# First attention's output projection moved ahead of the series product; squarings computed in both orientations

### What is the reference?

```python
mu = jnp.mean(x, axis=-1, keepdims=True)
var = jnp.mean((x - mu) ** 2, axis=-1, keepdims=True)
xn = (x - mu) * jax.lax.rsqrt(var + EPS) * ln_gamma + ln_beta
abel_out = _gelu(xn @ abel_w + abel_b)
logits = xn @ moe_gate_w + moe_gate_b
topw, topi = jax.lax.top_k(logits, K)                    # K = 2 of E = 8
topw = jax.nn.softmax(topw, axis=-1)
w_dense = jnp.sum(jax.nn.one_hot(topi, E) * topw[..., None], axis=-2)
h = _gelu(jnp.einsum('bsd,edh->ebsh', xn, ew1) + eb1[:, None, None, :])
eo = jnp.einsum('ebsh,ehd->ebsd', h, ew2) + eb2[:, None, None, :]
moe_out = jnp.einsum('ebsd,bse->bsd', eo, w_dense)
for i in range(NROT):                                    # NROT = 3, gens are antisymmetric
    moe_out = moe_out @ expm(gens[i])
combined = jnp.concatenate([abel_out, moe_out], axis=-1)
gate = jax.nn.sigmoid(combined @ gc_w + gc_b)
mixed = abel_out * (1.0 - gate) + moe_out * gate
return residual + mixed
```

### What does the change do?

On TensorE the output projection of the first attention now follows its values directly; the series product (12 passes) comes behind it. Half of the next product (`mid` x `high`) moves from the end of the attention behind `up(0)` of the expert layer, and the three transposes of the series' sum behind `up(1)`. The squarings start at step 2 instead of 0. Squarings 1 and 2 compute both orientations by products (12 passes), as squaring 0 did already, where one orientation was computed (6 passes) and turned by three transposes. ScalarE copies the first orientation out of PSUM and VectorE the second. ScalarE instead of VectorE makes `xnT`, and copies the next keys and values after the first expert. On VectorE the two steps of the series (`series_eighth`, `series_sum`) move behind the layer norm, the second one between the gate's scores and the gate's weights.

```diff
--- before.py
+++ after.py
@@ -263,7 +263,7 @@
             "negF_ready", "w1_made", "stat_ready", "stat_half", "feat_ready", "mlp_ps", "mlp_ready", "logt_ready", "tinv_ready", "ein_ready")]
         gen_ps, gen2_ready, lift_ready, mid_ready, pw_summed, pw_turned, pw_ready, sq_ps, sq_ready = [sem(n) for n in (
             "gen_ps", "gen2_ready", "lift_ready", "mid_ready", "pw_summed", "pw_turned", "pw_ready", "sq_ps", "sq_ready")]
-        turn_ready = sem("turn_ready")
+        first_half = sem("first_half")
         high_summed, low_summed = sem("high_summed"), sem("low_summed")
         head_exp_ready, rstd_ps, rstd_row_ready, q_scaled = [sem(n) for n in (
             "head_exp_ready", "rstd_ps", "rstd_row_ready", "q_scaled")]
@@ -630,6 +630,12 @@
             def experts(m):
                 if m:
                     norm_turned([1, 3, 7][m])
+                else:
+                    act.wait_ge(xnT_ps, TURN[1])
+                    act.wait_ge(layer_made, GAMMA_MADE)
+                    act.wait_ge(params_loaded[1], 16)
+                    nc.scalar.activation(xnT[:, 1], bank[4][:, xnT_at], ACT.Identity, bias=par("ln_beta"),
+                                         scale=gammac[:]).then_inc(xnT_ready, 1)
 
                 def router():
                     act.wait_ge(gap_ready, m + 1)
@@ -662,14 +668,14 @@
                                                         ACT.Gelu, bias=expert(m, e)[:, bias_at + c:bias_at + c + 1])
                         last.then_inc(h_ready, 1)
                     if m == 0 and e == 0:
-                        squared_half(0, 0)
-                        squared_half(0, 1).then_inc(sq_ready, 1)
+                        keys_values(1, 2)
                         act.wait_ge(abel_ps, 1)
                         nc.scalar.activation(abel[:, 0], bank[5][:, 0:128], ACT.Gelu).then_inc(abel_ready, 1)
                     if m == 0 and e == 1:
-                        squared_half(1, 0).then_inc(turn_ready, 1)
-                    if m == 0 and e == 2:
-                        squared_half(1, 1).then_inc(sq_ready, 1)
+                        act.wait_ge(pw_turned, 1)
+                        copy(pw[:, 1], bank[7][:, 0:384].rearrange("p (g n) -> p g n", g=3)).then_inc(pw_ready, 1)
+                    if m == 0 and 2 <= e < SQUARINGS + 1:
+                        squared_half(e - 2, 0).then_inc(first_half, 1)
                     if m and e == 0:
                         router()
                     if m == 1 and 2 <= e < 5:
@@ -723,9 +729,6 @@
 
             act.preload_act_table(ACT.Exp)
             attention(0)
-            keys_values(1, 2)
-            act.wait_ge(pw_turned, 1)
-            copy(pw[:, 1], bank[7][:, 0:384].rearrange("p (g n) -> p g n", g=3)).then_inc(pw_ready, 1)
             experts(0)
             act.wait_ge(v3_ps, 1)
             copy(V3, bank[7][:]).then_inc(v3_ready, 1)
@@ -776,7 +779,6 @@
 
                     nc.vector.tensor_scalar(veps[:, 8:9], mv[:, 1, 1:2], EPS, None, ALU.add).then_inc(mv_ready, 1)
                     residual(0)
-                    series_sum()
                 if n in (2, 3, 4, 7):
 
                     nc.vector.tensor_scalar(xn[:, n], src, mv[:, n, 0:1], None, ALU.subtract).then_inc(xn_ready, 1)
@@ -813,15 +815,12 @@
                 nc.vector.scalar_tensor_tensor(pw[:, 0], bank[6][:, 0:384].rearrange("p (g n) -> p g n", g=3), X4 * FOURTH,
                                                pw[:, 0], ALU.mult, ALU.add).then_inc(pw_summed, 1)
 
-            def squared(k, a=0):
+            def squared(k):
 
                 power = pws[(k + 1) % 2]
                 if k < SQUARINGS - 1:
-                    dve.wait_ge(sq_ps, 2 * k + a + 1)
-                    last = nc.vector.tensor_copy(power[:, a], bank[6 + a][:, 0:384].rearrange("p (g n) -> p g n", g=3))
-                    if a == 0:
-                        last.then_inc(turn_ready, 1)
-                        return
+                    dve.wait_ge(sq_ps, 2 * k + 2)
+                    last = nc.vector.tensor_copy(power[:, 1], bank[7][:, 0:384].rearrange("p (g n) -> p g n", g=3))
                 else:
 
                     dve.wait_ge(sq_ps, 2 * k + 1)
@@ -875,8 +874,6 @@
                 dve.wait_ge(av_done, K + 1)
                 link(nc.vector.reciprocal(rinv[:], sums_at(K)))
                 nc.vector.tensor_tensor(oT[:, K], values_at(K), rinv[:], ALU.mult).then_inc(oT_ready, 1)
-                if K == 0:
-                    series_eighth()
                 dve.wait_ge(out_ps, K + 1)
 
             def residual(K):
@@ -971,12 +968,10 @@
             def experts(m):
                 layer_norm([1, 3, 7][m])
                 if m == 0:
-
-                    dve.wait_ge(xnT_ps, TURN[1])
-                    dve.wait_ge(layer_made, GAMMA_MADE)
-                    nc.vector.tensor_scalar(xnT[:, 1], bank[4][:, xnT_at], gammac[:], par("ln_beta"), ALU.mult,
-                                            ALU.add).then_inc(xnT_ready, 1)
+                    series_eighth()
                 gate_scores(m)
+                if m == 0:
+                    series_sum()
                 lag = LAG[1]
                 if m == 1:
 
@@ -1023,10 +1018,10 @@
                     if m == 1 and RING <= t < E:
                         gated(t)
 
-                    if m == 0 and 0 < e < 2 * SQUARINGS - 4:
-                        squared((e + 3) // 2, (e - 1) % 2)
-                    elif m == 0 and 0 < e < 2 * SQUARINGS - 2:
-                        rotation_step(e - (2 * SQUARINGS - 4))
+                    if m == 0 and e < SQUARINGS:
+                        squared(e)
+                    elif m == 0 and e < SQUARINGS + 2:
+                        rotation_step(e - SQUARINGS)
                     if e == 4 and m != 1:
 
                         dve.wait_ge(acc_done, ACC_BEFORE[m] + e + 1)
@@ -1391,8 +1386,6 @@
                     less_maxima(3)
                     for r in range(GR):
                         values(r)
-                    pe.wait_ge(lift_ready, 1)
-                    product(gen2, lift, 6).then_inc(gen_ps, 1)
                 else:
                     pe.wait_ge(q_ready, 4)
                     pe.wait_ge(km_ready, 5)
@@ -1423,8 +1416,8 @@
                 mm(out_of(K), oT[:, K], wo_by_tile[:, K], start=False, stop=True).then_inc(out_ps, 1)
                 if K == 0:
 
-                    pe.wait_ge(mid_ready, 1)
-                    product_half(mid, high, 6, 0).then_inc(gen_ps, 1)
+                    pe.wait_ge(lift_ready, 1)
+                    product(gen2, lift, 6).then_inc(gen_ps, 1)
 
             def causal(r):
 
@@ -1461,14 +1454,15 @@
                 product_half(left, right, ps, 0)
                 return product_half(left, right, ps, 1)
 
-            def squaring(k, halves=(0,)):
+            def squaring(k):
                 power = pws[k % 2]
                 if k:
+                    pe.wait_ge(first_half, k)
                     pe.wait_ge(sq_ready, k)
                 else:
                     pe.wait_ge(pw_ready, 1)
                 if k < SQUARINGS - 1:
-                    for a in halves:
+                    for a in range(2):
                         product_half(power, power, 6, a).then_inc(sq_ps, 1)
                 else:
 
@@ -1477,13 +1471,6 @@
                                   stop=True)
                     last.then_inc(sq_ps, 1)
 
-            def turned(k):
-
-                pe.wait_ge(turn_ready, k)
-                for i in range(3):
-                    last = nc.tensor.transpose(bank[7][:, 128 * i:128 * (i + 1)], pws[(k + 1) % 2][:, 0, i, :], ident)
-                last.then_inc(sq_ps, 1)
-
             def rotation_step(k):
 
                 pe.wait_ge(sq_ready, SQUARINGS + k)
@@ -1492,12 +1479,6 @@
 
             def experts(m):
                 n = [1, 3, 7][m]
-                if m == 0:
-
-                    pe.wait_ge(pw_summed, 1)
-                    for i in range(3):
-                        last = nc.tensor.transpose(bank[7][:, 128 * i:128 * (i + 1)], pw[:, 0, i, :], ident)
-                    last.then_inc(pw_turned, 1)
                 turn_norm(n)
                 if m:
                     if m == 1:
@@ -1529,6 +1510,8 @@
                     last.then_inc(up_ps, 1)
 
                 def down(e):
+                    if m == 0 and e == 0:
+                        pe.wait_ge(v_ready, 2)
                     if m == 0 and e == E - 1:
 
                         pe.wait_ge(sq_ready, SQUARINGS)
@@ -1573,12 +1556,18 @@
                         down(t - lag)
 
                     if m == 0 and t == 0:
-                        squaring(0, (0, 1))
                         abelian()
-                    elif m == 0 and t < 2 * SQUARINGS - 2:
-                        squaring((t + 1) // 2) if t % 2 else turned(t // 2)
-                    elif m == 0 and t < 2 * SQUARINGS:
-                        rotation_step(t - (2 * SQUARINGS - 2))
+                        pe.wait_ge(mid_ready, 1)
```

(10 more changed lines are left out.)

### Where does the old version spend its time?

The page is one execution under the profiler, slowest core; times in us unless marked ns, Lnnn a source line. Parts: engine busy times, 40 slices in busy tenths (PEclk is TensorE's granted clock), DMA queues, the critical chain, the costliest instruction groups (busy, mean ns, idle before and its releaser), DMA issues.

```text
span 122.1 us, 2809 instructions; the slowest of 8 cores (120.4 to 122.1 us)
## 1 busy us (share of the span) xinstructions
PE 112.6 (92%) x1057; PEld 99.9 (82%) x1057; DVE 71.5 (59%) x256; ACT 62.8 (51%) x184; POOL 27.1 (22%) x54
## 2 busy tenths in 40 slices
PE   6989997999999998999999989968889998999992
PEld 6878995999987897897799957657779987899991
DVE  1278386525667679435389884977864765332141
ACT  4026703784447899970077366832800443475650
POOL 5148918191003000100870006201001003000000
PEclk9999999999999999557999999999999999999999
DMA  3789999999999999400000000000000000000000
GB/s 46 138 201 194 253 265 324 369 334 330 333 341 331 316 315 323 205 16 0 0 0 5 3 0 3 5 0 0 0 0 5 0 0 0 0 5 3 0 0 24
DMA packets 4048, 14.31 MB, mean 117 GB/s; under 512 B 577, under 2 KB 1730, under 8 KB 3394
## 3 DMA queue, kind: packets, MB, share of 16 engines
q1 hardware_dynamic: 4034, 14.13, 37.6%
HBM read 14.06 MB, written 0.07 MB: 116 GB/s over the span
## 4 chain that ended last, share of the span: by engine, by line
PE 67%; DVE 14%; ACT 7%; issue 4%; DMA 4%; SPq 1%; POOLq 0%; POOL 0%; DVEq 0%
PE bank L1528 15%; PE bank L1545 12%; PE bank L1320 6%; PE bank L1441 5%; ACT hs L560 5%; PE bank L1455 4%; DMA params<-params_in 4%; PE bank L1286 2%; PE bank L1295 2%; PE bank L1369 2%; DVE negmb L867 2%; PE bank L1307 1%; ACT L565 1%; PE bank L1250 1%; PE bank L1423 1%
## 5 line engine op out<-in xcount | busy, mean ns | idle before, releaser
L1528 PE MATMUL bank<-xnT,moe 128*128 128x128 f32 x160 | 21.8, 278 | 0.3 <-DVE xnT L788 0.3
L1441 PE MATMUL bank<-ones 128*128 128x128 f32 x140 | 20.9, 295 | 1.1 <-POOL ones L403 1.1
L1441 PEld LDWEIGHTS bank<-ones 128*128 128x128 f32 x140 | 19.3, 212 | 1.1 <-POOL ones L403 1.1
L1528 PEld LDWEIGHTS bank<-xnT,moe 128*128 128x128 f32 x160 | 19.5, 192 | 0.7 <-DVE xnT L788 0.7
L661 ACT ACTIVATE hs<-bank,moe 128x128 f32<-128x128 f32 x48 | 13.9, 366 | 8.3 <-PE bank L1528 8.3
L1545 PE MATMUL bank<-moe,hs 128*128 128x128 f32 x120 | 16.6, 277 | 0.3 <-DVE hs L1061 0.3
L1545 PEld LDWEIGHTS bank<-moe,hs 128*128 128x128 f32 x120 | 14.8, 192 | 0.7 <-DVE acc L1017 0.4
L397 POOL TENSOR_TENSOR rstd<-veps,neghalf 128x1 f32<-128x1 f32 x7 | 3.9, 557 | 39.8 <-DVE veps L774 33.8
L1017 DVE SCALAR_TENSOR_TENSOR acc<-bank,wgt,acc 128x128 f32<-128x128 f32 x16 | 5.6, 350 | 10.2 <-PE bank L1545 10.1
L512 ACT ACTIVATE early<-bank 128x384 f32<-128x384 f32 (+2 forms) x10 | 4.7, 479 | 6.1 <-PE bank L1695 1.9
L1320 PE MATMUL bank<-Ex,Vz 128*32 128x128 f32 x96 | 6.7, 325 | 0.0
(11 more groups left out here) (329 smaller groups left out, 222.5 us busy)
## 6 DMA issues: line engine op xcount, KB each, us to landing
moe<-moe_in SPq DMA_DIRECT2D x4, 1028.0 KB, 17.0
moe<-moe_in SPq DMA_DIRECT2D x4, 768.0 KB, 17.7
moe<-moe_in SPq DMA_DIRECT2D x4, 514.0 KB, 12.0
params<-params_in SPq DMA_DIRECT2D x1, 1100.0 KB, 11.9
params<-params_in SPq DMA_DIRECT2D x1, 802.0 KB, 8.1
params<-params_in SPq DMA_DIRECT2D x1, 768.0 KB, 10.1
params<-params_in SPq DMA_DIRECT2D x1, 455.0 KB, 5.9
early<-gens_in SPq DMA_DIRECT2D x1, 384.0 KB, 5.0
```

Of the source, the lines that this page charges most:

```text
L1441: mm(bank[ps][:, 0:128], ones[:], ones[:], start=True, stop=True)
L1528: last = mm(up_at(m, e)[:, cols], expert(m, e)[:, cols], xnT[:, n], start=True, stop=True)
```

### What were the times without the change?

| what | value |
| --- | --- |
| measured time, median of 3 runs | 123.36 us (122.94 to 123.82) |
| profiled execution, its own time | 123.79 us |
| profiled execution, span of the slowest core (core 1) | 122.1 us |
| spans of the cores | 120.4 to 122.1 us |
| granted TensorE clock, mean of a core | 0.972 (core 1) to 1.000 (core 3) |
| busy share of the span: PE, PEld, DVE, ACT, POOL | 92%, 82%, 59%, 51%, 22% |
| chain that ended last, by engine | PE 67%, DVE 14%, ACT 7%, issue 4%, DMA 4% |
| `experts(0)`, router at 20.24 us to the end of its down products at 34.21 us | all pieces of the chain are PE |

### What was expected?

TensorE was taken to set the pace, each added pass or wait in the expert stage moving the end. Terms -1.0 + 1.7 + 0.3 + 0.6 gave +1.6 us, taken as +1.4: 124.8 us, range 123.7 to 125.7.

### Did it help?

Slower: a run takes 1.7% more time than it did.

The changed kernel takes 125.5 us (median, 125.4 to 126.15) beside 123.5 us for the kernel before on the same chip: ratio 1.0166, 95% interval 1.014 to 1.0192. It is 2.0 us slower.

What follows compares the result with a forecast made beforehand.

Steps and rivals of the forecast that it cites:

- norm and router earlier: Ahead of the expert layer: norm begins near 16.55 instead of 17.55 us, router near 19.25 instead of 20.24; -1.0 us.
- half product, three transposes moved in: Expert stage: takes over six series passes (0.67 us) and three transposes (0.33 us), both ahead of the norm before.
- second orientations of squarings 1 and 2: Expert stage: six passes (0.67 us) replace three transposes (0.33 us) in each of two squarings; 2 x 0.34 us more.
- new waits behind the series sum and the gate weights: Expert stage: VectorE's series sum holds the transposes about 0.3 us; later gate weights leave TensorE 0.6 us idle.
- the weights' wait may be partly absorbed: Expert stage: allowance, together with varying copy times, for taking +1.4 us instead of the summed +1.6 us.
- The other side: Expert stage: sum and weights in time, seven squaring steps instead of ten remove some 1 us of hidden stalls; near 123.0 us.

### Why was the prediction right, and which of its steps missed?

**In short.** Forecast were 124.8 us (123.7 to 125.7) and slower; measured are 125.5 us beside 123.5 us. The kernel became 2.0 us slower because the expert layer, in which TensorE has no slack, received 2.8 us of work and waits, while the earlier norm gave back only 0.9 us. The stretch from the attention's last reciprocal to the first product with the joined rotation went from 19.65 to 21.56 us, and nothing behind it made that up (the cores needed 85.0 us before and 85.2 us after from the new `x` on). By size: the waits for the series sum and the gate weights 0.86 us (taken away with all passes kept, the stretch fell from 21.56 to 20.70 us and the ratio to before from 1.0188 to 1.0113), the second orientations of two squarings 0.69 us (put alone into the kernel before, they took the stretch from 19.65 to 20.34 us, ratio 1.0076), and the rest, 1.91 - 0.86 - 0.69 = 0.36 us, is the early norm (-0.87) set against the half product and transposes that moved behind it (+1.04), with 0.2 us of other pieces.

**The sum, term by term.**

| term | forecast | measured |
| --- | --- | --- |
| norm and router earlier | -1.0 us | -0.87 us: the router starts 4.60 us behind the reciprocal, 5.47 before |
| half product, three transposes moved in | +1.0 us | 0.68 + 0.36 = +1.04 us |
| second orientations of squarings 1 and 2 | +0.67 us | +0.69 us |
| new waits behind the series sum and the gate weights | +0.9 us | +0.86 us |
| more, on other pieces | none | the rest to 1.91: 0.2 us |
| stretch | +1.6 us | +1.91 us |

The measured 0.2 us of other pieces is worked out from the chain: squaring 1 took 1.42 us where two halves take 2 x 0.67, and squaring 3 took 0.75 us where it took 0.69 before (0.14 together).

**The steps that missed.** The time came out 0.7 us over the point forecast and 0.2 us inside the range's upper end. From its sum of +1.6 us the prediction took off 0.2 us and forecast +1.4, "since the weights' wait may be partly absorbed". Nothing was absorbed: with the gate weights moved ahead of the series sum the stretch fell by 0.48 us, and with the transposes one step later as well by 0.86 us. In this stage, whose chain held TensorE alone, nothing was there to absorb a wait. The 0.2 us of other pieces had no term in the sum. The gain of the early norm was taken 0.13 us too large: the norm itself began 0.92 us earlier, and ScalarE's copy of the turned tile (0.46 us) takes longer than VectorE's did (0.41 us).

**The new waits.** The prediction said that the series sum on VectorE would follow the half product and hold the transposes for 0.3 us, and that the gate weights behind it would hold TensorE for 0.6 us. The trace of the kernel after has PEld waits (waits of TensorE's weight load) of 0.4 us for the sum and 0.5 us for the weights: the half product ends at 21.77 us, the weights come at 23.67, and TensorE starts turning them at 23.73. Between these it has only 1.23 us of work (two up products of 0.45 and the transposes of 0.33). The Trainium skill, Perfetto Trace Analysis, section Optimization Strategies, advises when the matmul engine idles to "optimize those engines that are blocking the critical path to keep the matmul engine going"; the two reorderings that did so here (the gate weights ahead of the sum, the sum's transposes one step later) took 0.86 us off the stretch, with not one pass fewer.

**What the early norm is worth.** With only the series product put back ahead of the output projection, the router started 0.92 us later and, on the one core whose granted clock stayed at 1.00, the stretch grew by 0.93 us. (On the other seven the clock fell behind the longer wait, and the kernel took 130.37 us; see the last section.) So the move does what it was forecast to do. It cannot win by itself, because TensorE's passes are not fewer: the half product and the transposes (1.04 us), which ran ahead of the router while the norm was made, now stand behind it. Seen over the whole stretch, moving work gains only idle time that it fills.

**The other side.** The strongest way to a faster kernel was that ten steps of the squaring ladder hid stalls of 1 us that the chain books as PE time. They did not: with six passes in place of three transposes in the old order the stretch grew by 0.69 us, the passes' own length. But the ladder's spacing matters in the new order: with squarings 1 and 2 turned by transposes there, one squaring a step, the stretch grew by 0.60 us although 0.67 us of passes went, since each copy (0.50 us on ScalarE, 0.57 us on VectorE) then stood on the path and TensorE idled 1.3 us for them. Starting the squarings two steps later and computing both orientations belong together; the 0.69 us can be booked as a price of the late start.

### What carries over to other kernels?

- Where the chain of a stage holds one engine only, its passes and waits add up one for one, and a prediction by counting them is good to 0.3 us here. Count the work that a move brings into the stage as well as what it takes out of the way, and take nothing off the sum for slack that no row shows.
- When a step of an in-order engine moves behind another's result, look at what stands behind it in that engine's program. Here the gate weights inherited the wait of a series sum that they don't need; the other order of the two took 0.48 us off the stretch.
- Before work is taken out of a wait of TensorE, reckon with the clock: a hole of 1.6 us cost 0.9 us of later start and, on seven of eight cores, 0.7 to 3.0 us more of slower passes.
- Before a product is replaced by a cheaper transpose of its copy, count both copies of the ladder: 0.67 us of passes saved cost 1.3 us of waits where no other work stood between.

### What did the runs show of the hardware?

With the series product put back ahead of the projection, TensorE waited 1.6 us for the normalised tile and 0.7 to 0.8 us for its copy, with one transpose between, on every core. I had expected such a wait to cost its own length only. Behind it, or within it, the granted clock fell to 0.50, its level of 1.2 GHz, on seven of the eight cores. On core 1 it fell at about 19.0 us, still in the longer wait, and on cores 0, 2 and 3 at 19.6 to 20.1 us, in the shorter one. Windows of core 1:

```profile
18.00:19.00 1.00, 0.00 (x0) 0.00 (x0) 0.56 (x3) 0.00 (x0) 1.00 (x2) 0.98 0.90 321
19.00:20.00 1.00, 0.47 (x1) 0.18 (x1) 0.90 (x2) 0.46 (x1) 0.86 (x2) 0.50 1.04 280
```

On cores 4, 5 and 6 it fell at 21 to 22 us, when TensorE had worked again without a break for 1.5 us or more. It rose again at about 24 to 25 us on these and at 25.7 to 26.9 us on cores 0 to 3. Core 7, with the same program and the same waits, stayed at 1.00. The six passes of the half product took 1.29 us on core 4, where they took 0.68 on core 7. The stretch took 22.49 us on core 7, 23.19 to 23.74 us on cores 4 to 6 and 25.03 to 25.46 us on cores 0 to 3. So a wait of 1.6 us cost up to 3.0 us more than its own length, and what it cost differed from core to core.

In the first profiles of the kernels before and after, whose longest PEld wait there is 0.7 us, no core's clock fell in this stretch. The Trainium skill, TensorE: Matmul & The Clock Gate, section What's actually happening, says that the throttled state is the default and that activity releases it; the traces agree in that the fall comes in or behind the wait and not in the busy stretch ahead of it, where the clock was 1.00. Why one core of eight escaped, and why the others fell at different distances from the wait, these runs do not settle.

A smaller fall, to 0.81, came without such a wait, close to the end of the stretch: on cores 0 to 3 at about 33.5 us where six passes took the place of the three transposes in the kernel before, and at about 36 us in the second profile of the changed kernel, while cores 4 to 7 of the same profiles stayed at 1.00 there. No core of these two profiles took over 0.08 us more for the stretch than the others.
